# Which experts' full blocks are left to the narrow units, and in which order the outputs are gathered: an attention and mixture-of-experts kernel

**Profile.** The page is one execution under the profiler, slowest core; times in us unless marked ns, Lnnn a source line. Parts: engine busy times, 40 slices in busy tenths (PEclk is TensorE's granted clock), DMA queues, the critical chain, the costliest instruction groups (busy, mean ns, idle before and its releaser), DMA issues. The chain is left out here.

```text
span 1287.2 us, 29278 instructions
## 1 busy us (share of the span) xinstructions
PE 1191.8 (93%) x10676; PEld 1011.8 (79%) x10676; DVE 938.4 (73%) x1702; ACT 676.3 (53%) x1070; POOL 448.9 (35%) x373
## 2 busy tenths in 40 slices
PE   1899999999999999999999986299989999999995
PEld 1788888888888888888888865288868888866663
DVE  4879999999999999999999985433494333344442
ACT  2846666666666666666656654234434344345452
POOL 3500004302320330232033137589997000440486
PEclk7999999999999999999999998599999999999998
DMA  9601022112221220220221031455543212482498
GB/s 316 212 19 49 15 53 67 43 59 51 59 61 33 69 77 15 75 69 28 62 63 43 10 116 56 125 149 162 149 135 91 48 42 51 103 153 42 102 155 187
DMA packets 155655, 109.93 MB, mean 85 GB/s; under 512 B 70720, under 2 KB 148800, under 8 KB 155520
## 3 DMA queue, kind: packets, MB, share of 16 engines
q1 hardware_dynamic: 128208, 60.17, 18.5%
q0 software_dynamic: 16912, 38.02, 12.2%
q10 hardware_dynamic: 10400, 9.87, 2.3%
HBM read 57.49 MB, written 37.03 MB: 73 GB/s over the span
## 5 line engine op out<-in xcount | busy, mean ns | idle before, releaser
L621 PE MATMUL ps_out<-val_hi,p_hi 128*128 128x257 f16 x1024 | 282.6, 276 | 4.9 <-DVE x_io L881 4.1
L621 PE MATMUL ps_out<-val_hi,p_lo 128*128 128x257 f16 x1024 | 280.4, 274 | 0.0
L594 PE MATMUL ps_scores<-qT_hi,kT_lo 128*128 128x256 f16 x1024 | 279.1, 273 | 0.0
L594 PE MATMUL ps_scores<-qT_lo,kT_hi 128*128 128x256 f16 x1024 | 279.1, 273 | 0.0
L594 PE MATMUL ps_scores<-qT_hi,kT_hi 128*128 128x256 f16 x1024 | 279.0, 272 | 0.0
L621 PE MATMUL ps_out<-val_lo,p_hi 128*128 128x256 f16 x1024 | 278.9, 272 | 0.0
L1531 DVE SCALAR_TENSOR_TENSOR ps_ab<-act_a,ps_ab 128x256 f32<-128x256 f32 x213 | 91.4, 429 | 243.7 <-ACT act_a L1462 243.3
L771 ACT ACTIVATE e_sb<-t_sb,scales 128x1024 f32<-128x1024 f32 x128 | 147.2, 1150 | 169.5 <-DVE t_sb L1016 169.4
L1333 PE MATMUL ps_ab<-xs_both,w_hi 128*128 128x256 f16 x1200 | 206.1, 274 | 21.6 <-DVEq L1527 21.6
L452 POOL TENSOR_SCALAR rstd<-mv 128x2 f32<-128x2 f32 x16 | 14.5, 903 | 555.1 <-DVE mv L894 555.1
L1462 ACT ACTIVATE act_a<-ps_ab 128x256 f32<-128x256 f32 x213 | 81.8, 384 | 233.7 <-PE ps_ab L1333 189.4
(11 more groups left out here) (223 smaller groups left out, 2144.9 us busy)
## 6 DMA issues: line engine op xcount, KB each, us to landing
stage<-in_adj SPq DMA_DIRECT2D x64, 256.0 KB, 2.9
stage<-in_w_t POOLq DMA_DIRECT2D x21, 768.0 KB, 5.3
ys_d<-zero SPq DMA_DIRECT2D x7, 1152.0 KB, 11.4
ys_d<-y_sb ACTq DMA_DIRECT2D x25, 256.0 KB
t_sb<-in_x SPq DMA_DIRECT2D x8, 512.0 KB, 8.2
x_io<-in_x SPq DMA_DIRECT2D x16, 256.0 KB, 3.5
x_d<-x_io SPq DMA_DIRECT2D x16, 256.0 KB, 2.2
ys_d<-y_sb ACTq DMA_DIRECT2D x21, 128.0 KB
```

What stands on the lines that cost most here:

```text
L594: last = pe.matmul(ps_s[n % 2][:, s, :], kT[a][:, c, kt * P:(kt + 1) * P], q_t[w][:, r, c, :], start=(i == 0), stop=(i == len(terms) - 1))
L621: last = pe.matmul(ps_o[q][:, 0:width], (p_hi, p_lo)[a][:, slot, s * QB + q * P:s * QB + (q + 1) * P], val[w][:, kt, 0:width], start=(g == ...
```

**Timings so far.**

- median of 3 runs: 1286.88 us (1286.06 to 1288.24)
- the profiled execution, time and span: 1288.89 us, 1287.2 us
- TensorE busy: 1191.8 us (93%)
- VectorE, ScalarE, GpSimd busy: 938.4, 676.3, 448.9 us
- gathers of lower rows (L1297): 32, about 0.98 us each
- gathers of higher rows (L1309): 32, about 1.55 us each
- mean granted TensorE clock: 0.973

**Task.**

```python
x = x + gnn(layernorm(x), adj, Wq, Wk, Wv)
def ffn(xf):                                    # 4096 x 256
    weights, indices = top_k(xf @ gate_w.T, 2)
    weights = softmax(weights)
    for e in range(8):
        h = silu(xf @ w1[e].T) * (xf @ w3[e].T)
        out = out + combine[:, e:e + 1] * (h @ w2[e].T)
x = x + ffn(layernorm(x))
```

**Modification.** The number of wide units stays 25. Before, they took the first 25 full blocks, counted from expert 0, and the full blocks left over were the last experts'. Now the wide units take the last 25, and those left over are the first experts'. GpSimd's queue of gathers gets another order, and VectorE's computation of the gather indices is spread over wide units from the 15th on, not from the 8th.

```diff
             link(dve.tensor_tensor_scan(full_end, ones_e, full, 0.0, ALU.mult, ALU.add))
-            link(dve.tensor_scalar(wide_end[:, 1:E + 1], full_end, float(WIDES), None, ALU.min))
+            link(dve.tensor_scalar(wide_end[:, 1:E + 1], full_end, full_end[:, E - 1:E], float(WIDES),
+                                   ALU.subtract, ALU.add))
+            link(dve.tensor_scalar(wide_end[:, 1:E + 1], wide_end[:, 1:E + 1], 0.0, None, ALU.max))
             link(dve.tensor_tensor(wides, wide_end[:, 1:E + 1], wide_end[:, 0:E], ALU.subtract))
@@ experts
+    COMBINE = WIDES * 3 // 5
@@ gpsimd
-            for i in range(PARTS):
+            early = PARTS - 2
+            for i in range(early):
                 low_rows(i)
                 if i >= 1:
                     add_own(i - 1)
-            add_own(PARTS - 1)
-            for i in range(PARTS):
+            for i in range(early - 1):
                 add_high(i)
+                if i == 0:
+                    add_own(early - 1)
+            for i in range(early, PARTS):
+                low_rows(i)
+                add_high(i - 1)
+                add_own(i)
+            add_high(PARTS - 1)
@@ vector
-                    if b >= WIDES // 3:
-                        combine((b - WIDES // 3) * HC + hc)
+                    if b >= COMBINE:
+                        combine((b - COMBINE) * HC + hc)
```

**Effect.** Run time went up by 1.6%.

The changed kernel took 1309.19 us (median of 5 runs, 1306.80 to 1311.06) against 1288.22 us for the kernel before, measured beside it: ratio 1.0162, 95% interval 1.0144 to 1.0179. The profiled execution's span is 1307.9 us, 20.7 us more than before, with the same number of matmuls and 2.8 us less TensorE busy time. So the loss is waiting.

What follows compares the result with a forecast made beforehand. TensorE, waiting for split weights, bounds the expert stage's opening and GpSimd's gathers the end: 1284.5 us plus 13 or 25.5 gives 1297 or 1310, about 1321 with four blocks left over. Forecast 1309 us, range 1294 to 1324.

Steps and rivals of the forecast that it cites:

- The main cause: Opening of the expert stage: TensorE waits for expert 1's weights, ready only at 851.61 us; costs 13 or 25.5 us.
- three forecast cases: Expert stage and gather end: expert 0 keeps one wide block, none, or four blocks are left over; 1297, 1310, 1321 us.
- 1297 us (expert 0 keeps one wide block): Expert stage opening: TensorE stalls 11.3 us after unit 0 and some 1.5 for second weights; 1284.5 plus 13.
- 1310 (it keeps none): Expert stage opening: TensorE starts 24 us late and loses some 1.5 us more; 1284.5 plus 25.5.
- 1321 (four are left over): Gather end: with four full blocks left over, the last low part waits for eighteen narrow units; about 1321 us.
- the terms of its tail: GpSimd's end after about 1251.5 us: 5 low gathers, 7.4 high, about 6 own rows, 7.4 high, 6 tail; about 1284.5.
- its terms for four blocks left over: Gather end: 10+2L narrow units before the last low part, eighteen for L=4, one each 6.52 us; about 1321 us.
- its case without a stall: Expert stage: expert 0 keeps at least two wide blocks, TensorE never waits, shorter gather tail; about 1282 us; faster 0.09.
- nothing later gives the late start back: After the expert stage opens: all following work is TensorE's chain, so the 13 or 25.5 us stay lost.
- 2 to 3 us of gain: GpSimd's end: the reorder takes 20 of 32 higher-row gathers off the end; about 1284.5 us before any TensorE stall.

**Why the prediction was right.**

The forecast was slower, at 1309 us, and the kernel took 1309.19 us. The main cause was the one named. That the total came so close is partly luck: TensorE won back 9.7 us that the forecast had called lost, the gathers at the end took 6 to 7 us more than forecast, and which of three forecast cases would hold could not be known.

A wide unit is 256 rows of one expert and a narrow unit 128. GpSimd collects the results in eight parts of the tokens: for each part first the lower of every token's two result rows (a low part), then the token's own row, then the higher result row (a high part).

**The main cause: TensorE enters the expert stage 25 us late.** The reasoning was that the full blocks left over, taken from the first experts, leave expert 0 with one wide block or none, and that TensorE must then wait for expert 1's weights, which GpSimd splits only by about 852 us. Shown. Expert 0 has three full blocks and three are left over. The first wide unit, now expert 1's, started at 852.92 us instead of 827.60, with 46.1 us of idle time before it instead of 21.6, and 1.66 us more went into waiting for the next piece. With the whole change kept and only the weights loaded and split in the order 1 to 7, then 0, the kernel took 1281.52 us, 27.7 less. The weights are split in one order, and TensorE was given another.

**Which case held: read in part, in part chance.** The old trace shows when GpSimd's gathers were released: the last two low parts came free after seven and ten narrow units. That fits experts of 3 or 4 full blocks and three or four left over, but it does not say which expert has how many. The forecast summed 1297 us (expert 0 keeps one wide block), 1310 (it keeps none) and 1321 (four are left over), and put its figure at the middle one, which was the true one. Three of its sums slip by 1 to 3 us: the terms of its tail add up to 31.8 us where its own times imply 33, its terms for four blocks left over give 1323, and its case without a stall is 1284.5 in one place and 1282 in the other. The sums also run on the time axis of the trace, where the changed kernel ended at 1307.9 us, about 2 us before the 1310.

**Missed: part of the late start is given back.** The forecast said that nothing later gives the late start back. The store of the first wide unit came 26.6 us later than before (871.77 us against 845.15), that of the sixteenth narrow unit only 17.0 us later (1266.20 against 1249.25). Of the 9.7 us, 7.6 show in the units beside which the index computation used to run, a term that the forecast did not price; the other 2 us were not traced to one cause. In the kernel before, the index instructions of VectorE delayed its halves of the hidden rows and TensorE behind them; four wide units took 55.06 us, and four took 47.43 in the changed kernel over the same time. With only this part of the change made, the kernel took 1279.61 us, 8.4 less than before (between 5.2 and 10.4).

The trace of the kernel before shows what held the index instructions. Seventeen of them ran longer there than behind GpSimd's splitting, for example 2.50 us against 0.22. Each of the seventeen ended just after the GpSimd instruction beside it had ended: the five on 128x512 elements 0.53 to 0.55 us after (they take 0.68 us alone), the other twelve 0.02 to 0.08 us after. Three of GpSimd's instructions were in turn 0.3 us longer than their like where a VectorE instruction was still running. So the two engines took turns, instruction by instruction; that is shown.

The Trainium skill's page "SBUF — State Buffer", section "SBUF: two separate sides", says that a VectorE instruction in a 2-port performance mode, or one with two SBUF inputs beside a GpSimd instruction that reads SBUF, shares one port pair with GpSimd, that whichever starts first has it for the whole instruction, and that the other is blocked meanwhile. These traces agree with it in the main: thirteen of the seventeen have two inputs in SBUF, while the reduction, with one input (0.68 us in both places), and the instructions with one input in PSUM (0.43 us) were not held. Four held ones have a single input, as one that took 2.46 us against 0.17; whether they ran in a 2-port mode no run shows. Three held ones began, by the trace, 0.1 to 0.4 us ahead of GpSimd's instruction and were held all the same. The port as the reason is therefore argued; the turn-taking and the gain of 8 us are shown.

**Mis-sized: the new tail is longer than forecast.** From the release of the last low part to the end the prediction had about 32 us: 5 for low gathers, 7.4 for high ones, 6 for the own rows, 7.4 for high ones, 6 to finish. Measured in the changed kernel, from 1271.60: 4.9, then 2.9 of waiting for a unit whose store took 5.8 us to land, 7.1, 8.6 for the own rows, 7.2 and 5.6, together 36.3 us. Beyond that the last low part began 5.4 us after the store that it needed was issued (1266.20), where in the kernel before it began 2.5 us after its store (1212.60 against 1210.13). The own rows of the last part now stand between two batches of gathers; in the kernel before they were issued at 1219.70 and landed some 8 us later, long before they were wanted at 1274.

**What the parts are worth together.** With the late index computation in all of them, the old blocks and old gathers took 1279.61 us, old blocks and new gathers 1298.89, new blocks and old gathers 1343.94, both new 1309.19. The new gather order alone costs 19.3 us, the new blocks alone 64.3, and the pair 29.6: with the new blocks the new order is needed, without them it only loses. The 64.3 fit an estimate from two rows: the last low part waits for sixteen narrow units instead of ten, 6.52 us each and so 39.1 us, and TensorE starts 25.3 us late. Each of the three differences carries the uncertainty of 1279.61, about 2.6 us. Even the pair with the weights in the right order (1281.52) is not measurably better than neither, where the forecast gave the new gather order 2 to 3 us of gain if TensorE was not held up: the 20 gathers taken off GpSimd's end were replaced by waits for late units and for the own rows. So the net of the change is 8.4 us gained by the index computation and 29.6 lost by the new blocks with the new gathers, of which the order of the weights explains 27.7.

**What to carry to other kernels.**

When the order in which units consume something is changed, look at once at who produces it, in which order and with what lead: here three blocks shifted from the first expert turned a lead of about 12 us (expert 1 was first needed after three units of some 12 us from 827.60, and its weights were ready at 851.61) into a stall of 25 on the busiest engine. A queue worked in program order should be laid out by the time at which each item is released, and a release that counts units moves whenever the units are renumbered. Small side work on VectorE beside a GpSimd phase may cost several times its own duration, here up to fourteen times (2.46 us against 0.17); put it where GpSimd is idle. To see what holds a slow instruction, compare its end with the ends of what ran beside it.

**What the runs showed of the hardware.**

While GpSimd split weights, seventeen of VectorE's small index instructions took up to 2.80 us each, where the same instructions took 0.15 to 0.68 us once the splitting was over, and each ended within 0.6 us after the end of the GpSimd instruction beside it. Those that fill the hidden rows from PSUM and SBUF kept their 0.42 us in both kernels. Adding 512 KB of own rows into SBUF by an accumulating transfer landed 6.6 us after its issue in the kernel with the weights turned, and the next gather began 7.5 us after that issue; in the changed kernel it landed 8.3 us after its issue and the gather began 9.1 us after it. In both the last stores of results ran beside it, so they do not explain the difference, and its cause is open.
